# Attention units: a product with V in one piece, the four score matmuls split among the maxima

## The edit

`times_v` runs its two pieces without anything between them. `scores_t` takes the heads that it is to do, so that a unit's four score matmuls (per piece) are issued as head 0, heads 1 and 2, head 3, with shares of the maxima between them. In units right behind a turn of the output or of the input (`after_ot`, `after_xt`) all maxima come behind the whole product, where before half of them came between its pieces.

```diff
--- before.py
+++ after.py
@@ -531,23 +531,26 @@
                     mm.then_inc(mx_mm, 1)
                     yield
 
-            def scores_t(b, f, g, u, h):
-
-                if u == 0 and h == 0:
+            def scores_t(b, f, g, u, h, heads=(0, 1)):
+
+                if u == 0 and h == 0 and 0 in heads:
                     pe.wait_ge(m_rows, b * 192 + 48 * (g + 1))
-                if g > 0 or u > 0:
+                if 0 not in heads:
+                    pass
+                elif g > 0 or u > 0:
                     pe.wait_ge(exp_done, b * 72 + 18 * g + 2 * u + h - 1)
                 elif f is not None:
                     pe.wait_ge(h_lo, f * 32 + 30 + 2 * h)
                 else:
                     pe.wait_ge(mx_read, MX_FIRST)
-                for i in range(2):
+                for i in heads:
                     for t, a, e, col in ST_UNITS[u]:
                         mm = pe.matmul(psum[:, 2 * h + i, col:col + e - a],
                                        k_st[0:KM, STACK_OF[g], 2 * h + i, t * P:(t + 1) * P],
                                        q_st[0:KM, STACK_OF[g], 2 * h + i, a:e],
                                        start=True, stop=True, skip_group_check=True)
-                mm.then_inc(st_mm, 1)
+                if 1 in heads:
+                    mm.then_inc(st_mm, 1)
 
             def times_v(b, f, g, u):
 
@@ -573,10 +576,7 @@
                                        probs[:, (NU * g + u) % RING, j, col:col + e - a],
                                        start=(t == 0), stop=(u == NU - 1 or (bank == 0 and u == 4)),
                                        skip_group_check=True)
-                    if i == 0:
-                        yield
                 mm.then_inc(pv_done, 1)
-                yield
 
             def turn_o(b, g):
 
@@ -598,25 +598,23 @@
                             project_qk(b + 1, 0, 0)
                             project_qk(b + 1, 0, 1)
                         early = f is not None and g == 0 and u < LAG
-                        if not early:
-                            scores_t(b, f, g, u, 0)
-
-
                         after_ot = u == OT_UNIT + 1 and 0 < g < G - 1
                         after_xt = u == XT_UNIT + 1 and g in (1, 2) and not last
-                        places = 2 if after_ot or after_xt else 4
-                        share = [0] * (4 - places) + [spread(n, i, places) for i in range(places)]
+                        share = [0] * 3 + [n] if after_ot or after_xt else [spread(n, i, 4) for i in range(4)]
+                        if not early:
+                            scores_t(b, f, g, u, 0, (0,))
                         take(steps, share[0])
                         if not early:
-                            scores_t(b, f, g, u, 1)
+                            scores_t(b, f, g, u, 0, (1,))
+                            scores_t(b, f, g, u, 1, (0,))
                         take(steps, share[1])
+                        if not early:
+                            scores_t(b, f, g, u, 1, (1,))
+                        take(steps, share[2])
                         if u >= LAG:
-                            product = times_v(b, f, g, u - LAG)
+                            times_v(b, f, g, u - LAG)
                         elif g > 0:
-                            product = times_v(b, f, g - 1, NU - LAG + u)
-                        else:
-                            product = None
-                        take(product, 1)
+                            times_v(b, f, g - 1, NU - LAG + u)
                         if ot or xt:
                             assert n == 0
                             pe.wait_ge(mx_read, b * MXB + taken)
@@ -630,8 +628,6 @@
                             pe.wait_ge(normed, b * 4 + g)
                         if after_xt:
                             pe.wait_ge(xt_copied, (b + 1) * 2 + g)
-                        take(steps, share[2])
-                        take(product, 1)
                         take(steps, share[3])
                         taken += n
 
@@ -642,7 +638,7 @@
                             project_qk(b + 1, 1, u - 4)
                 assert taken == MXB
                 for u in range(NU - LAG, NU):
-                    take(times_v(b, f, G - 1, u), 2)
+                    times_v(b, f, G - 1, u)
 
             def out_project(b, f, last):
```

## What the kernel has to compute

```python
q, k, v = heads(x @ wq), heads(x @ wk), heads(x @ wv)      # 16 heads of 16
q, k = rope(q), rope(k)
scores = einsum('hbqd,hbkd->hbqk', q, k) / sqrt(16)
scores = where(causal, scores, -inf)
o = einsum('hbqk,hbkd->hbqd', softmax(scores), v) @ wo
x = layernorm(x + o)
x = layernorm(x + ffn(x))                                  # 512 (x, -x) -> 1024 -> 1024 -> 256
```

## The kernel as it stood

| | |
|---|---|
| median of three runs | 2056.56 us |
| span of the profiled execution | 2049.6 us |
| TensorE matmul busy | 1897.2 us, 93% |
| TensorE weight load busy | 927.4 us, 45% |
| VectorE busy | 1424.7 us, 70% |
| ScalarE busy | 854.3 us, 42% |
| GpSimd busy | 371.0 us, 18% |
| DMA moved | 99.53 MB, mean 49 GB/s |
| chain that ended last | PE 72%, issue 9%, DVE 8%, DMA 4%, ACT 3% |

### Profiler output for the unedited kernel

One profiled execution on the slowest core, in us unless ns is written; L12 is line 12 of the kernel. 1 busy time (PEld: TensorE's weight loads), 2 busy tenths in 40 slices (PEclk: granted clock), 3 DMA queues, 4 the chain that ended last, 5 costly groups with the idle time before them and its releaser, 6 DMA issues.

```text
span 2049.6 us, 36362 instructions
## 1 busy us (share of the span) xinstructions
PE 1897.2 (93%) x12320; PEld 927.4 (45%) x12320; DVE 1424.7 (70%) x4350; ACT 854.3 (42%) x996; POOL 371.0 (18%) x366
## 2 busy tenths in 40 slices
PE   5699999998999989999899989999899999999898
PEld 3243555335553445435454344543445435553444
DVE  4785598755987559874798557976589765987244
ACT  1356422662236622465225642256331663226621
POOL 4211220231211211112211122011220221201100
PEclk9599999999999999999999999999999999999999
DMA  5620521205302143023232040320503205302000
GB/s 156 118 32 2 93 61 34 43 17 78 83 12 43 40 56 83 23 32 67 44 72 49 2 87 23 79 43 3 94 32 62 44 2 92 63 12 43 2 0 21
DMA packets 69824, 99.53 MB, mean 49 GB/s; under 512 B 13328, under 2 KB 32528, under 8 KB 69648
## 3 DMA queue, kind: packets, MB, share of 16 engines
q1 hardware_dynamic: 69648, 97.16, 24.6%
HBM read 62.79 MB, written 33.55 MB: 47 GB/s over the span
## 4 chain that ended last, share of the span: by engine, by line
PE 72%; issue 9%; DVE 8%; DMA 4%; ACT 3%; SPq 2%; POOL 1%; DVEq 0%; POOLq 0%; ACTq 0%
PE psum L475 17%; PE psum L524 11%; PE psum L571 11%; PE psum L546 9%; PE psum L464 5%; PE psum L429 5%; PE psum L491 5%; PE psum L382 3%; DMA k_st<-scratch 3%; ACT region L759 2%; PE psum L673 2%; PE psum L406 2%; DVE mx L1022 2%; SPq L325 2%; DVE mx L1018 2%
## 5 line engine op out<-in xcount | busy, mean ns | idle before, releaser
L759 ACT ACTIVATE region<-psum 128x1024 f32<-128x1024 f32 x576 | 560.8, 1024 | 337.7 <-PE psum L546 335.1
L1022 DVE TENSOR_REDUCE mx<-psum 128x1 f32<-128x512 f32 (+2 forms) x1120 | 578.9, 526 | 138.5 <-PE psum L524 127.6
L475 PE MATMUL psum<-region,w 128*128 128x512 f16 x2048 | 519.8, 378 | 0.0
L524 PE MATMUL psum<-k_st,q_st 96*128 96x512 bf16 (+3 forms) x1536 | 449.7, 338 | 58.1 <-DMA k_st<-scratch 33.7
L752 ACT ACTIVATE region<-psum 128x512 f16<-128x512 f32 x256 | 153.1, 598 | 557.0 <-PE psum L475 445.2
L546 PE MATMUL psum<-q_st,k_st 99*128 99x512 bf16 (+3 forms) x1536 | 321.9, 329 | 16.3 <-DMA q_st<-m_parts 8.2
L571 PE MATMUL psum<-region,v_all 128*32 128x256 f32 (+3 forms) x4096 | 335.2, 419 | 0.0
L864 POOL TENSOR_SCALAR_AFFINE_SELECT region<-region 128x512 f32<-128x512 f32 x256 | 168.4, 677 | 831.5 <-ACT region L759 831.5
L524 PEld LDWEIGHTS psum<-k_st,q_st 96*128 96x128 bf16 x1536 | 138.3, 98 | 344.6 <-issue 74.2
L475 PEld LDWEIGHTS psum<-region,w 128*128 128x128 f16 x2048 | 195.1, 97 | 213.4
L1026 DVE CUSTOM_DVE_ANT_0 dump<-psum,tri_sb 128x128 bf16<-128x128 f32 x896 | 235.5, 281 | 0.0
(11 more groups left out here) (80 smaller groups left out, 1330.0 us busy)
## 6 DMA issues: line engine op xcount, KB each, us to landing
scratch<-parts SPq DMA_DIRECT2D x32, 768.0 KB, 4.0
q_st<-scratch SPq DMA_DIRECT2D x192, 128.0 KB, 5.3
k_st<-scratch SPq DMA_DIRECT2D x192, 128.0 KB, 7.6
x_in<-in_x SPq DMA_DIRECT2D x8, 1024.0 KB, 9.9
out<-y SPq DMA_DIRECT2D x16, 512.0 KB, 3.0
q_st<-m_parts SPq DMA_DIRECT2D x96, 8.0 KB, 1.9
region<-in_k SPq DMA_DIRECT2D x1, 1024.0 KB, 10.0
cos_sb<-in_cos SPq DMA_DIRECT2D x1, 512.0 KB, 5.5
```

Source lines behind the costliest of these rows:

```text
L475: mm = pe.matmul(psum[:, q, :], w1[:, c, o * P:(o + 1) * P], a[:, c, :], start=(c == 0 and i == 0), stop=(c == 7 and i == 1), skip_group_c ...
L524: mm = pe.matmul(psum[:, mx_bank(b, e), col:col + end - a], q_st[0:KR, buf, j, t * P:(t + 1) * P], k_st[0:KR, buf, j, a:end], start=True, ...
L759: act.activation(probs[:, U % RING, 2 * h:2 * h + 2, :], psum[:, 2 * h:2 * h + 2, :], ACT.Exp, scale=SCALE).then_inc(exp_done, 1)
L1022: op = dve.tensor_reduce(mx[:, g % 2, j, t, a // BANK:a // BANK + 1], psum[:, bank, col:col + wide], AX.X, ALU.max)
```

## Timing with the edit

The kernel now needs 0.88% more time.

| | before | after |
|---|---|---|
| median of the runs | 2055.95 us (4 runs, 2051.89 to 2060.22) | 2074.66 us (4 runs, 2070.97 to 2076.38) |
| ratio, 95% interval | | 1.0088 [1.0069, 1.0106] |
| span of the profiled execution | 2049.6 us | 2072.3 us |
| TensorE matmul busy | 1897.2 us | 1892.1 us |
| VectorE busy | 1424.7 us | 1414.3 us |

The kernel became 0.9% slower. The two profiled executions are 22.7 us apart; the medians 18.7 us. In the new kernel the matmul of a transposed score is L548, that of the product L574, and VectorE's two reads of a maximum are L1018 and L1022.

What follows compares the result with a forecast made beforehand. TensorE and VectorE were taken as almost level in units with maxima. Of some 33 us saved on TensorE, VectorE lets 16 us arrive; less 6 us lost, 10 us off 2056.6 gives about 2047 us, range 2031 to 2065 us.

Steps and rivals of the forecast that it cites:

- Joining the halves saves TensorE 0.24 us a unit: Units with a maximum between product halves: 0.14 us from joining plus 0.10 us for one passage; 17 units, 4.1 us a sequence.
- The uneven spacing: Maxima in the changed units: three within about 1.1 us, then a gap of 1.3 us, with only two banks between the engines.
- Splitting the scores costs nothing: Cutting the scores into single heads should cost nothing, as score and maximum both stream bf16 and are already adjacent.
- VectorE, idle about 4%, gives back 2 us a sequence, 16 us in all: In stretches with maxima, VectorE's idle share limits what arrives of TensorE's saving to 2 us a sequence, 16 us in all.
- Three units of a sequence lose 0.3 us each with all maxima in a row: Where all maxima follow the whole product, TensorE waits for VectorE about 0.3 us more: 3 x 7 x 0.3 = 6 us lost.
- The gain of the early units: No separate term: part of the 17 units a sequence counted at 0.24 us each.
- The way to a slower kernel: Uneven spacing starves VectorE behind two short maxima, 0.15 us in 17 x 8 units, 20 us: 2067 us; chance of slower 0.24.

## Afterwards

### Why the prediction was wrong

The forecast was 2047 us, in 2031 to 2065 us, against 2056 us before; 2074.66 us was measured, a ratio of 1.0088 [1.0069, 1.0106].

**The main cause.** In the kernel a maximum is a score matmul whose result VectorE reads, and it may start only when VectorE has read the one two before it, as there are two PSUM banks for them. The kernel became slower because the new order took other TensorE work (a score, half a product) out of places where it had filled such a wait, and spaced the maxima so unevenly that VectorE, too, stood idle more often. In four consecutive units with 4 or 5 maxima each (group 1 unit 8 to group 2 unit 2) the time went from 12.89 to 13.90 us a sequence; TensorE's waits for VectorE's reads grew from 22.1 to 42.2 us over the span and VectorE's for the maxima from 127.6 to 153.1 us, while the busy time of both fell. With the new order in the late units alone, group 1 unit 4 onward, the kernel took 2076.87 us (ratio 1.0107 [1.0070, 1.0145]), with it in the early units alone 2055.59 us (1.0000 [0.9983, 1.0017]). With VectorE's reads of the diagonal columns (0.28 us each) left out in both orders, the four units were 0.2 us shorter in the new order instead of 1.0 us longer, and the cost of the new order fell from 18.7 to 5.3 us (2048.41 against 2043.13 us). So in these four units, 7 us of the loss in seven sequences, the cause is shown. In the other late units the new order cost 0.85 us a sequence, 6 us in all, with full and with lighter reads alike; they hold the units right behind a turn of the input or output, told below.

**Joining the halves saves TensorE 0.24 us a unit: right as a price, too high as a count.** Where TensorE sets the pace, in units of group 0 and 1 with three maxima, the unit became shorter by 0.24 us (0.15 to 0.24 us). The forecast counted 17 such units a sequence, every one with a maximum behind the first piece; in three of them, unit 2 of groups 0, 1 and 2, the product has a single piece, nothing was there to join, and unit 2 of group 0 kept its 3.48 us. That leaves 14 units, 3.4 us a sequence instead of 4.1. A maximum behind the product's 32-column f32 matmuls costs 0.32 us, one behind bf16 scores 0.22 us. The Trainium skill, page TensorEngine Tiling (Array Packing), section Key Properties, says that a change of tiling mode drains TensorE. The trace agrees in direction with its 0.32 against 0.22 us, but the type of the numbers changes at the same place, and no run told the two apart.

**The uneven spacing: right as a picture.** The forecast had three maxima within 1.1 us and then a gap of 1.3 us; in the changed kernel three came within 1.27 us and the next 1.33 us later, where before they stood 0.66 to 0.89 us apart.

**Splitting the scores costs nothing: wrong.** With the scores split and the product left in two pieces the kernel took 2064.97 us (1.0052 [1.0032, 1.0072]). In group 1 unit 8 the first maximum starts 0.52 us after the unit's first score in both orders, held by a read. The old order does two scores in that time, the new one; the last head's score moves behind the second maximum, and the maximum behind it comes 0.22 us later, at a VectorE that already waits. The forecast priced a reordering by the matmuls' own prices and not by the waits that they fill.

**The step that failed: VectorE, idle about 4%, gives back 2 us a sequence, 16 us in all.** It took the saving on TensorE to turn into less idle time on VectorE. That holds only if maxima come before VectorE needs them and TensorE has other work while it waits for a read. Instead the late units became 1.85 us a sequence longer, 13 us in seven. In the four dense units VectorE was idle for 1.04 of 12.90 us before and for 1.79 of 13.90 us after. The price of a maximum on VectorE, 0.81 us, was too high as well: it added two reads whose records overlap, while 17 maxima kept VectorE busy for 11.86 us, 0.70 us each. So VectorE had 8% to give in these units, not 4%, and gave nothing, as its idle time and TensorE's come from the order and not from the sum.

**Three units of a sequence lose 0.3 us each with all maxima in a row: right in direction, near in size.** These are the units right behind a turn. Giving them their old order back, with the rest of the late units new, made them and the units between them 0.6 us a sequence shorter in all (forecast 0.9 us). The times of those two kernels were 2076.87 and 2070.39 us. In group 1 unit 7 TensorE waits 0.57 us for a read before the third maximum, where before the second half of the product filled that time.

**The gain of the early units** (0.8 us a sequence) was counted in full and does not reach the end. It ends at the wait for the stack of group 3 (the operands that a DMA brings for its matmuls), whose landing comes 13.2 us after the last score of group 0 on average in either kernel (12.3 to 14.4 us).

**The way to a slower kernel** was named rightly in its main part, VectorE starved behind two short maxima, at 0.15 us in 17 units of eight sequences, 2067 us. VectorE does wait more, but with more in fewer units: 0.25 us on average in each of the four densest units of seven sequences, nothing in the first sequence, a gain in most units with three maxima. TensorE's own waits for reads, and the split of the scores, were not in it. It was given a chance of 0.24 only.

**What stays open.** The late units explain 1.85 us a sequence, 13 us in seven, of 18.7 us. The rest lies at the wait for the stack and between the sequences, where the runs scatter. The joined product with the scores in their old halves was not run, so the two halves of the change are not fully told apart. The granted clock may have a part. In the ten microseconds from just before that wait's end in sequence 2, the mean clock is 0.83 before and 0.73 after (the third number from the end of the row; first the row of before):

```profile
633.00:643.00 10.00, 9.21 (x66) 4.74 (x66) 3.92 (x11) 5.04 (x6) 2.44 (x4) 0.83 0.00 0
```

```profile
636.90:646.90 10.00, 8.66 (x56) 4.21 (x57) 3.24 (x9) 3.90 (x5) 2.38 (x4) 0.73 0.00 0
```

In both, a part of the stretch runs at half clock (1.2 instead of 2.4 GHz), near a wait in which TensorE was idle for 2.5 us before and 4.0 us after. Of 24 runs of the kernel before, the four fastest (2045 to 2049 us) had a mean clock of 0.967 to 0.970, the four slowest (2060 to 2063 us) one of 0.963 to 0.964; the changed kernel ran at 0.959 to 0.963. But the mean clock does not order the kernels: with the new order in the early units alone it was 0.961 to 0.965 at the time of the kernel before, and with the lighter reads in the old order 0.959 to 0.962 in a kernel that was 12.4 us faster. No run isolated the clock, so it is a possibility for the rest, not a cause shown.

### What to carry to other kernels

Where two engines hand work over through two buffers and both are above 90% busy, as here, look at the distances between the hand-overs, not at the sums: keep the distance below the consumer's time for what lies in the buffers, and be slow to trade an even order for a cheaper one. Before moving an instruction, ask which wait it fills where it stands: here a score of 0.22 us, taken out of a wait for a read, made a unit 0.22 us longer. A saving on the producer is worth having only in the units where the consumer has slack, so a change should be made by unit and its sign read from each unit, not from a count times a price. And a gain ahead of a wait of fixed length, such as a transfer started by an earlier event, ends there.

### What the runs showed of the hardware that was not expected

- A half product (four 32-column f32 matmuls in the code, eight instructions in the trace) costs 0.57 us, sixteen instructions in a row 1.00 us; one maximum behind them 0.32 us against 0.22 us behind bf16 scores. So each break of the product costs TensorE 0.24 us in all, and units 4 and 7 of group 0 and unit 1 of group 1, with three maxima, got shorter by just that.
- Two score matmuls of 512 columns in a row took 0.43 us at a granted clock of 1.00, 0.22 us each, in a sustained stream of weight loads and matmuls. The Trainium skill, page TensorE: Matmul & The Clock Gate, section Back-to-back issue gap, gives about 131 ns a matmul for such a stream and N / 2.4 + 2.5 ns, 216 ns for 512 columns, for an isolated matmul. The trace differs from the first figure and meets the second, and the measurement decides.
- Leaving out 896 reads of 0.28 us took VectorE's busy time from 1424.7 to 1261.0 us and made the kernel only 12.4 us faster (2043.13 against 2055.5 us), although VectorE had been 92% busy in the dense units.
